# Global attention with three pairs of score banks, four score products issued together, one bank for value sums, and one bank shared by the output chain and the preparation

## What was changed

The eight banks are dealt out anew. Scores get three pairs of banks, used in turn, and the four score products of a unit are issued one after the other, ahead of everything else in a step; the second wait is for the exponential one pair further back than before. Value sums have one bank, so the first value products of a query tile wait until VectorE has copied out the sum of the tile before. The chain and the preparation share bank SIDE, each use waiting for the read of the one before; after the last units the chain moves to bank 3. The preparation is placed by estimated loads of TensorE and VectorE for each step, where it was placed at fixed steps before. The local attention and the mixture of experts keep their banks. The diff, cut to its core:

```diff
+TENSOR_LOAD = {"xT": 45, "project0": 76, "project1": 76, "logits": 40, "wT0": 45, "wT1": 45}
+VECTOR_LOAD = {"stats": 150, "std": 130, "norm": 111, "xT": 69, "project0": 70, "project1": 70, "swap": 50, "squares": 130,
+               "logits": 90, "newton1": 120, "newton2": 100, "rotate": 82, "split": 132, "copies": 95,
+               "compare": 125, "max": 45, "rank": 125, "choose": 90, "weigh": 90, "wT0": 69, "wT1": 69}
+TENSOR_ROOM, VECTOR_ROOM = 110, 215
...
-    steps += Q(0, "split", "copies") + Q(1, "std", "norm") + Q(0, "turn", "turn") + weights[NW:] + [("K", n) for n in range(KEPT_BUSY)] + [("G", -1)] + Q(1, "xT", "xT")
+    steps += Q(0, "split", "turn") + Q(1, "std", "norm") + weights[NW:] + [("K", n) for n in range(KEPT_BUSY)] + [("G", -1)] + Q(1, "xT", "xT")
...
-    place(0, [Q(1, "project0", "project1"), Q(1, "swap", "squares"), Q(1, "newton1", "newton1"), Q(1, "newton2", "rotate"),
-              Q(1, "split", "split"), Q(1, "copies", "turn"), Q(1, "logits", "logits")])
+    place(0, [Q(1, "project0", "project0"), Q(1, "project1", "project1"), Q(1, "swap", "squares"), Q(1, "newton1", "newton2"),
+              Q(1, "rotate", "rotate"), Q(1, "split", "split") + Q(1, "logits", "logits"), Q(1, "copies", "turn")])
     for i, low in enumerate(lows):
         place(12 + 3 * i, [[low]])
-    for qh, at in ((2, 8), (3, 21), (4, 35), (5, 49)):
-        place(at, one_by_one(Q(qh, "stats", "norm")) + [[]] + one_by_one(Q(qh, "xT", "project1")))
-        place(at + 7, [Q(qh, "swap", "swap") + (Q(qh, "logits", "logits") if qh < 4 else [])] + one_by_one(Q(qh, "squares", "split")))
-        place(at + 13, [Q(qh, "copies", "turn")])
+    tensor, vector = [0] * len(between), [0] * len(between)
+    taken = {0, 1, 5}
+    for u, (b, t, kt) in enumerate(UNITS):
+        tensor[max(u - 1, 0)] += 86 if t == kt else 0
+    for end in ENDS:
+        vector[end + 2] += 69
+    for turn in TURNS:
+        for i, (pe_load, dve_load) in enumerate(((45, 55), (11, 29), (30, 29))):
+            tensor[turn + LAG * i] += pe_load
+            vector[turn + LAG * i] += dve_load
+
+    def room(items, at):
+
+        used = {}
+        for step in items:
+            k = step[-1]
+            while k in TENSOR_LOAD and (at in taken or tensor[at] + TENSOR_LOAD[k] > TENSOR_ROOM) or vector[at] + VECTOR_LOAD[k] > VECTOR_ROOM:
+                at += 1
+            if k in TENSOR_LOAD:
+                taken.add(at)
+            tensor[at] += TENSOR_LOAD.get(k, 0)
+            vector[at] += VECTOR_LOAD[k]
+            between[at].append(step)
+            used[k] = at
+            at += 2 if k == "norm" else 1
+        return used
+
+    free, emptied = 7, 0
+    for qh, earliest in ((2, 7), (3, 7), (4, 29), (5, 45)):
+        head = room(Q(qh, "stats", "norm"), max(free, earliest))
+        body = room(Q(qh, "xT", "project1") + (Q(qh, "logits", "logits") if qh < 4 else []) + Q(qh, "swap", "copies"),
+                    max(head["norm"] + 2, emptied, 39 if qh == 4 else 0))
+        between[body["copies"]] += Q(qh, "turn", "turn")
         if qh >= 4:
-            place(at + 16, [Q(qh, "kz")])
-    place(66, one_by_one(Q(6, "stats", "norm")))
-    for b, at, turn in ((0, 10, 30), (1, 38, 58)):
-        for i, step in enumerate(R(b, "compare", "weigh")):
-            place(at + 2 * i, [[step]])
-        place(turn, one_by_one(R(b, "wT0")))
+            between[body["copies"] + 3] += Q(qh, "kz")
+        free, emptied = body["project1"] + 1, body["rotate"]
+        if qh in (3, 5):
+            room(R(qh // 4, "wT0"), body["project1"] + 4)
+    room(Q(6, "stats", "norm"), 65)
+    for b, at in ((0, 8), (1, 36)):
+        room(R(b, "compare", "weigh"), at)
     for u in range(NU + 2):
-        steps += [("G", u)] + between[u]
+        steps += [("G", u)] + sorted(between[u], key=lambda step: step[-1] in TENSOR_LOAD)
...
-        PAIR = [bank(0, 2), bank(4, 2)]
-        OB = [bank(2), bank(6)]
-        M = bank(3)
+        PAIR = [bank(0, 2), bank(2, 2), bank(4, 2)]
+        OB = bank(6)
         SIDE = bank(7)
+        TURN = bank(3)
...
+        def chain_bank(step):
+
+            return SIDE if step < NU + 2 else TURN
...
+            side_read = [(s_pe_, 6)]
+
+            def side_bank(read, count):
+
+                pe.wait_ge(*side_read[0])
+                side_read[0] = (read, count)
...
-                    if qh > 0:
-                        pe.wait_ge(s_pev, 2 * qh)
-                        pe.wait_ge(s_lgs, min(qh, 2 * B))
-                    if qh == 1:
-                        pe.wait_ge(s_pe_, 6)
-                    if qh == 4:
-                        pe.wait_ge(s_wts, 2)
+                    if 1 <= qh < 6:
+                        side_bank(s_xts, qh + 1)
...
-            def scores(u, part):
+            def scores(u):
+
                 b, t, kt = UNITS[u]
-                if kt == t and part == 0:
+                if kt == t:
                     pe.wait_ge(s_turn[t], 16 * (b + 1))
-                if u == 0 and part == 0:
+                if u == 0:
                     pe.wait_ge(s_pev, 2)
-                if u == 0 and part == 1:
+                    pe.wait_ge(s_lgs, 1)
+                    pe.wait_ge(s_zero, 7)
+                if u == 1:
                     pe.wait_ge(s_te, NW)
-                if u > 0:
-                    pe.wait_ge(s_ex, 2 * u + part - 1)
-                if u == 0 and part == 0:
-                    pe.wait_ge(s_zero, 7)
-                if kt == t:
-                    queries = later[:, :].rearrange("p (o q) -> p o q", o=1).to_broadcast([128, J, 128])
-                    for c in range(2):
-                        nc.tensor.matmul(PAIR[part][:, c * 512:(c + 1) * 512], far[:, :], queries, start=True, stop=False)
-                for c in (2 * part, 2 * part + 1):
-                    last = nc.tensor.matmul(PAIR[part][:, (c % 2) * 512:(c % 2 + 1) * 512],
-                                            kT[32 * c:32 * c + 32, b, kt * 128:(kt + 1) * 128],
+                banks = [PAIR[(2 * u + c // 2) % 3][:, (c % 2) * 512:(c % 2 + 1) * 512] for c in range(KVH)]
+                for part in range(2):
+                    if 2 * u + part > 2:
+                        pe.wait_ge(s_ex, 2 * u + part - 2)
+                    if kt == t:
+                        queries = later[:, :].rearrange("p (o q) -> p o q", o=1).to_broadcast([128, J, 128])
+                        for c in (2 * part, 2 * part + 1):
+                            nc.tensor.matmul(banks[c], far[:, :], queries, start=True, stop=False)
+                for c in range(KVH):
+                    last = nc.tensor.matmul(banks[c], kT[32 * c:32 * c + 32, b, kt * 128:(kt + 1) * 128],
                                             qT[32 * c:32 * c + 32, b, :, t * 128:(t + 1) * 128], start=kt != t, stop=True)
-                last.then_inc(s_sc, 1)
+                    if c % 2 == 1:
+                        last.then_inc(s_sc, 1)
 
             def pv(u):
                 b, t, kt = UNITS[u]
                 p = b * T + t
                 first = kt == t
-                if first and p >= 2:
-                    pe.wait_ge(s_o, p - 1)
+                if first and p >= 1:
+                    pe.wait_ge(s_o, p)
                 pe.wait_ge(s_ex, 2 * u + 2)
                 for c in range(KVH):
-                    last = nc.tensor.matmul(OB[p % 2][32 * c:32 * c + 32, :], v[:, b, kt, c, :], P[:, u % 4, c * 512:(c + 1) * 512],
+                    last = nc.tensor.matmul(OB[32 * c:32 * c + 32, :], v[:, b, kt, c, :], P[:, u % 4, c * 512:(c + 1) * 512],
                                             start=first, stop=u in ENDS)
                 last.then_inc(s_pv, 1)
 
-            def o_transpose(p):
-                if p > 0:
+            def o_transpose(p, at):
+                if chain_bank(at) is SIDE:
+                    side_bank(s_on, p + 1)
+                else:
+                    pe.wait_ge(s_ex, 2 * NU)
                     pe.wait_ge(s_x1, p)
                 pe.wait_ge(s_o, p + 1)
                 for j in range(J):
-                    last = nc.tensor.transpose(M[:, j * 128:(j + 1) * 128], oT[:, p % 3, j * 128:(j + 1) * 128], ident)
+                    last = nc.tensor.transpose(chain_bank(at)[:, j * 128:(j + 1) * 128], oT[:, p % 3, j * 128:(j + 1) * 128], ident)
                 last.then_inc(s_ot, 1)
 
-            def on_transpose(p):
+            def on_transpose(p, at):
+                if chain_bank(at) is SIDE:
+                    side_bank(s_ons, p + 1)
+                else:
+                    pe.wait_ge(s_ex, 2 * NU)
                 pe.wait_ge(s_on, p + 1)
-                nc.tensor.transpose(M[:, 0:128], on[:, p % 2, :], ident).then_inc(s_ont, 1)
-
-            def project_out(p):
+                nc.tensor.transpose(chain_bank(at)[:, 0:128], on[:, p % 2, :], ident).then_inc(s_ont, 1)
+
+            def project_out(p, at):
+                if chain_bank(at) is SIDE:
+                    side_bank(s_x1, p + 1)
```

(64 more changed lines are left out.)

## The computation

```python
B, S, D, H, KVH, HD = 2, 1024, 128, 16, 4, 8
def sdpa(q, k, v, mask):
    scores = jnp.einsum('bhqd,bhkd->bhqk', q, k) / np.sqrt(HD)
    scores = jnp.where(mask, scores, -1e30)
    return jnp.einsum('bhqk,bhkd->bhqd', softmax(scores), v)
def global_latent_attn(x, wq, w_kv_down, w_k_up, w_v_up, wo):
    q = split_heads(x @ wq, H)
    latent = x @ w_kv_down
    k, v = split_heads(latent @ w_k_up, KVH), split_heads(latent @ w_v_up, KVH)
    q, k = qk_norm(rope(q, BASE_G)), qk_norm(rope(k, BASE_G))
    return merge_heads(sdpa(q, repeat_kv(k), repeat_kv(v), causal)) @ wo
xn = layernorm(x)
s = xn + global_latent_attn(rmsnorm(xn, norm1_w), ...)
s = s + local_gqa_attn(rmsnorm(s, norm2_w), ...)
out = x + s * silu(moe(xn))
```

## The kernel as it stood

| what | value |
|---|---|
| time, median of 3 (lowest to highest) | 417.54 us (416.35 to 418.79) |
| the profiled execution's own time | 418.83 us |
| its span from the first to the last instruction | 417.1 us, 6056 instructions |
| mean granted TensorE clock, as a share of full speed | 0.979 |
| busy share of the span: TensorE (PE), VectorE, ScalarE, GpSimd | 91%, 74%, 59%, 15% |
| exponentials of global attention (line 802) | 28.1 us (start of the first) to 207.4 us (start of the last), 144 of them |
| chain of work that ended last, by engine | PE 61%, DVE 23%, ACT 8%, issue 6% |
| value products L597 and score products L584 in that chain | 12%, 7% |

### One profiled run, no edit

How to read it: one execution, slowest core, us unless ns; L and a number is a source line. 1 busy time by engine, 2 the same in 40 slices (tenths; PEclk the granted TensorE clock), 3 DMA queues, 4 the chain that set the end, 5 groups by cost and what they waited for, 6 DMA issues and landing times.

```text
span 417.1 us, 6056 instructions
## 1 busy us (share of the span) xinstructions
PE 377.8 (91%) x2145; PEld 165.5 (40%) x2145; DVE 307.8 (74%) x695; ACT 247.5 (59%) x304; POOL 63.1 (15%) x94
## 2 busy tenths in 40 slices
PE   1987999879799999999999989999899999999993
PEld 0742324214222322322255445554444555545551
DVE  5878856983845596483379999789977797859773
ACT  1677887777657788789942626353453636373631
POOL 6306104761400120130003100021000000000000
PEclk9999999999959999999999999999999999999998
DMA  5920230040063002103200313302032240300000
GB/s 164 294 65 0 47 18 2 2 64 0 2 181 86 2 0 64 15 3 65 22 6 0 88 33 58 102 1 95 23 64 42 69 152 0 100 3 25 2 0 25
DMA packets 54127, 20.70 MB, mean 50 GB/s; under 512 B 40081, under 2 KB 49985, under 8 KB 54097
## 3 DMA queue, kind: packets, MB, share of 16 engines
q1 hardware_dynamic: 54096, 20.31, 20.8%
HBM read 13.16 MB, written 1.11 MB: 34 GB/s over the span
## 4 chain that ended last, share of the span: by engine, by line
PE 61%; DVE 23%; ACT 8%; issue 6%; DMA 1%; DVEq 0%; ACTq 0%
PE ps L708 13%; PE ps L597 12%; PE ps L736 8%; PE ps L584 7%; PE ps L582 4%; PE ps L542 3%; ACT P L802 3%; DVE P L1192 3%; DVE P L1183 2%; PE ps L668 2%; ACT L830 2%; PE ps L606 2%; DVE rtmp L1053 2%; PE ps L526 1%; DVE P L1195 1%
## 5 line engine op out<-in xcount | busy, mean ns | idle before, releaser
L802 ACT ACTIVATE P<-ps 128x1024 f32<-128x1024 f32 x144 | 139.5, 1023 | 40.1 <-PE ps L584 38.9
L830 ACT ACTIVATE P<-ps,gub 128x512 f32<-128x512 f32 x64 | 43.2, 686 | 64.2 <-PE ps L708 63.0
L597 PE MATMUL ps<-P,v 128*32 128x512 f32 x576 | 79.9, 629 | 0.0
L736 PE MATMUL ps<-P,dnT 128*128 128x512 f32 x128 | 65.7, 596 | 0.1
L1183 DVE TENSOR_SCALAR P<-ps,gub 128x512 f32<-128x512 f32 x64 | 47.7, 745 | 10.4 <-PE ps L708 10.4
L584 PE MATMUL ps<-qkT 32*128 32x512 f16 x288 | 50.3, 395 | 4.1 <-ACT P L802 2.8
L708 PE MATMUL ps<-xh,guh 128*128 128x512 f16 x128 | 48.7, 380 | 4.6 <-ACT P L830 4.4
L1192 DVE SCALAR_TENSOR_TENSOR P<-P,wb 128x512 f32<-128x512 f32 x64 | 46.1, 720 | 5.7 <-ACT P L830 5.4
L708 PE MATMUL ps<-xl,guh 128*128 128x512 f16 x128 | 48.5, 379 | 0.0
L708 PE MATMUL ps<-xh,gul 128*128 128x512 f16 x128 | 48.5, 379 | 0.0
L1195 DVE SCALAR_TENSOR_TENSOR P<-P 128x512 f32<-128x512 f32 x64 | 45.2, 707 | 2.2
(11 more groups left out here) (157 smaller groups left out, 498.4 us busy)
## 6 DMA issues: line engine op xcount, KB each, us to landing
wb<-combine_rows SPq DMA_DIRECT2D x8, 1024.0 KB, 5.8
P<-_L_ffn_gate_up_proj_dram SPq DMA_DIRECT2D x4, 512.0 KB, 6.7
xs<-in_L_attn_hidden_dram SPq DMA_DIRECT2D x4, 256.0 KB, 3.9
P<-in_L_ffn_down_proj_dram SPq DMA_DIRECT2D x1, 1024.0 KB
qkT<-stk SPq DMA_TRANSPOSE x32, 2.5
kz<-qkT SPq DMA_DIRECT2D x16, 32.0 KB, 2.0
vb<-v SPq DMA_DIRECT2D x32, 8.0 KB, 1.9
out_dram<-pair_gt SPq DMA_DIRECT2D x2, 256.0 KB, 2.3
```

Source lines behind the costliest of these rows:

```text
L597: last = nc.tensor.matmul(OB[p % 2][32 * c:32 * c + 32, :], v[:, b, kt, c, :], P[:, u % 4, c * 512:(c + 1) * 512], start=first, stop=u in ...
L736: nc.tensor.matmul(Y, dnT[:, r, :], up[:, m % 4, :], start=False, stop=r == E * IT - 1).then_inc(s_dn, 1)
L802: nc.scalar.activation(P[:, u % 4, part * 1024:(part + 1) * 1024], PAIR[part], ACT.Exp, scale=EXP_SCALE).then_inc(s_ex, 1)
L830: nc.scalar.activation(act_in[:, n % 4, :], RING[(2 * n) % 3], ACT.Silu, scale=ALPHA / ACC, bias=gub[:, e, i:i + 1]).then_inc(s_gs, 1)
```

## Timing with the edit

Run time went down by 3.4%.

The changed kernel takes 402.96 us (401.58 to 403.71), against 418.17 us of the kernel before, timed with it: a ratio of 0.9655, 95% interval 0.9609 to 0.9701, which is some 14.5 us. (The two medians are 15.2 us apart.

What follows compares the result with a forecast made beforehand. Global attention was held bound by its exponentials, 140 of 180 us, with ScalarE and TensorE waiting on each other for the other 40. From 417.5 us, 15 regained and 3 charged gave about 405 us, range 396 to 414.

Steps and rivals of the forecast that it cites:

- four score products in four row quarters take what two take: Score products in global attention: four take about as long as two, up to 0.3 us a unit off TensorE, 22 us in all.
- ScalarE and TensorE wait on each other for about 40 us each: Global attention: ScalarE idles 40 us, 38.9 us ending on score products, while TensorE in calmer stretches waits on exponentials.
- 15 us of ScalarE's 40 us of waiting are regained: Global attention: cheaper score products and scores running ahead with a third pair of banks regain 15 of 40 us.
- the placement was given nothing: Preparation beside global attention: the predicted sum has no term for placing it by estimated loads.
- the one value bank costs 2 us: Between query tiles: a 0.69 us copy 15 times, 10 us if nothing hid it; mostly hidden, so 2 us charged.
- the shared side bank costs 1 us: Chain and preparation in global attention: sharing a bank makes TensorE wait on VectorE's order, 1 us charged.
- the new waits pull the clock down more often, 423 us: Global attention: idle TensorE loses clock, some 9 us, and exposed bank waits eat the gain; 423 us, slower given 0.15.
- the banks set at 12 us net: Global attention: 15 us regained by score products and third pair, against 3 us charged for value and side banks.

## Looking back

### Why the forecast of 405 us came out right, though by a sum that left out the larger part

The measured outcome is 403 us, 3.4% faster (ratio 0.9655, 0.9609 to 0.9701). It has two causes, and the larger wasn't forecast. The new placement of the preparation, alone with the old banks, took 8 us off (ratio 0.980). The new banks, alone with the old placement, took 2 us off (ratio 0.995). Both together took 14.5. So the banks are worth about 6 us on the new placement: with the old one TensorE's matmuls waited 20.5 us for VectorE, with the new one 10.9, since a shared bank and a single value bank make every late copy dearer. The intervals leave 2 to 10 us for these 6.

- *Step: four score products in four row quarters take what two take, so up to 22 us come off TensorE.* Right. Their busy time fell from 50.3 to 29.0 us, 21 us, and in the timeline four last 0.40 us where two lasted 0.39. The Trainium skill, "TensorE: Matmul & The Clock Gate", section "Part 3: Packing small matmuls — row/col tiling", says that tiles of the array with 32 rows each run at once; the trace agrees, by those 0.40 us.
- *Step: ScalarE and TensorE wait on each other for about 40 us each.* For ScalarE this holds: 38.9 us of waiting for score products. For TensorE it was misread: the 42.9 us are waits of its weight loads, which run beside matmuls in flight. Its matmuls stood for an exponential for only 4.2 us in the same stretch, and were busy 166 of 179 us. Of the two TensorE was much the nearer to its limit, ScalarE being busy 140 of those 179 us.
- *Step: 15 us of ScalarE's 40 us of waiting are regained by the products and by the slack of the third pair, as scores can then run ahead.* The total came out near (38.9 to 26.6 us on scores, and the stretch from the first to the last exponential is 18 us shorter), but the attribution failed. The products and the third pair, with the costs of the new banks, give 2 us without the placement and some 6 with it. In the changed kernel the products split in two pairs again cost 7 us, as much as the new banks bring in all. The slack is needed for them: when the four products had to wait as with two pairs of banks, the kernel took 429.7 us, in a single execution, and ScalarE's waiting for scores rose to 51.1 us. What slack is worth by itself stays open: with the products split it comes together with the waits for the one value bank, and over the last 71 of the 144 exponentials that kernel was no faster than with the old banks (81.6 against 82.4 us).
- *Step: the placement was given nothing.* This is the term that was missing from the sum. A stretch at 0.80 of the clock (115 to 135 us) was before the forecaster's eyes, and it was taken only as a price of a rival; nobody asked what had pulled the clock down there, and whether the change takes that away. The largest single cause was one collision: TensorE stood 2.63 us for VectorE's copy of the router's transpose, which was queued behind a Newton round, two of whose operations took 1.08 and 1.12 us beside GpSimd instead of 0.20 and 0.24; then followed some 10 us at half the clock, with 1.94 us for value products that take 1.06. Moving only this transpose six steps later in the kernel before gave 4 us (ratio 0.991), and executions of the kernel before that happened to keep a clock of 0.995 took 413.65 us instead of some 418. The other 4 us of the placement weren't taken apart; with it and the old banks no wait of a matmul for VectorE is listed in global attention, where the kernel before has 7.5 us of them.
- *Step: the one value bank costs 2 us.* Too small: put alone into the kernel before it costs 5 us (422.45 against 417.56 us). Seven handovers of 15 make TensorE wait, 1.3 us each, and behind two of them the clock fell. The 5 us are also a net figure, since the router's collision was milder in that run; outside the stretch with the collision it lost 10 us. In the changed kernel 2.9 us of such waits are left.
- *Step: the shared side bank costs 1 us.* Not measured by itself. With the old placement a transpose of the chain waited 3.8 us in one place for the router's copy; with the new one TensorE's matmuls wait 2.0 us in all for that copy, in three places.
- *Rival: the new waits pull the clock down more often, 423 us.* The mechanism exists, at one place. At 41 us TensorE stands for the value bank, and the clock falls:

```profile
42.96 1.72 PE L637 MATMUL ps<-P,v 128*32 128x512 f32 x8 [1.97 <-DVE oT L1203]
44.60 1.88 PE L589 MATMUL ps<-rwT,xT 128*128 128x8 f32 x8
46.41 0.61 PE L624 MATMUL ps<-qkT 32*128 32x512 f16 x4
46.96 0.48 PE L658 MATMUL ps<-k,on 128*128 128x128 f32 x1
47.37 1.94 PE L637 MATMUL ps<-P,v 128*32 128x512 f32 x8
```

  This is the timeline of TensorE's matmuls in the changed kernel. Value products take 1.94 us again, and between the 13th and the 25th exponential it takes 16.9 us where the kernel before took 14.1. By that the fall cost some 3 us, an estimate, since the two kernels also prepare different things there. The change took away two of the kind, which together had kept the clock low for some 14 us, against 7 now.

The sum thus came near by luck: two errors stood against each other, 8 us of placement left out, and the banks set at 12 us net where they are worth 2 to 6.

### What to carry to other kernels

A rewrite of a schedule in the same diff is a term of its own: look in the rows for the long single waits and the stretches at a low clock, name what each hangs on, and ask whether the step that causes it is moved. Small matmuls in different row quarters paid here only with their banks all free at once, so count the banks that this takes, and price the ones given up by how late the other engine reaches its copy, not by how long the copy lasts. A bank shared by two users makes one late copy hold up both, so even out the schedule before sharing one. And work taken off a busy engine is time only if nothing else then keeps it waiting: here 17.6 us less of TensorE's work gave 4.4 us of the stretch until its waits for VectorE were thinned out too.

### What the runs showed of the hardware beyond what was expected

- A single wait of TensorE of about 2 us was followed by a costly fall of the clock: after 2.63 us (before) and 1.97 us (changed) without a matmul, the granted clock was 0.50 in the following stretches, that is 1.2 GHz instead of 2.4, for some 10 and 7 us. The length of the wait doesn't settle it: a wait of 2.00 us in the kernel before had 3.4 us at the lower level behind it, one of 1.72 us in the kernel with the new banks and the old placement had a fall behind it, and one of 1.88 us in the kernel before with one value bank had none. The changed kernel's windows around its own:

```profile
41.00:43.00 2.00, 0.04 (x4) 0.04 (x7) 1.86 (x7) 1.94 (x2) 1.75 (x6) 1.00 0.00 0
43.00:46.00 3.00, 3.00 (x15) 1.51 (x15) 2.93 (x3) 0.00 (x0) 0.93 (x1) 0.54 0.00 0
46.00:50.00 4.00, 4.00 (x24) 1.20 (x27) 1.69 (x7) 2.06 (x3) 0.00 (x0) 0.50 0.11 26
```

- Two of VectorE's small operations stretched about fivefold beside GpSimd: the operation of line 955 on 128x80 has a median of 243 ns over eight, and took 1119 ns while GpSimd ran; that of line 954 took 1084 ns against a median of 202. The former ended within 0.1 us of GpSimd's second operation (111.12 + 1.12 = 112.24 and 109.87 + 2.27 = 112.14). The Trainium skill, "SBUF — State Buffer", section "SBUF: two separate sides", calls the port pair that the two engines share an exclusive lock, held for a whole instruction; the trace agrees for the former, whose two tensor inputs both lie in SBUF.
- The time of the kernel before follows its mean clock: it took 413.65 us at 0.995 and 417.3 to 418.9 us at 0.978 to 0.983. It isn't so for every kernel: the one with the new banks and the old placement took 413.71 us at 0.979 and 414.07 us at 0.986.
